# One attention stage of a transformer kernel: the value bias, two score banks and the order of side work are moved

## What was changed

The value bias is now added when the values are copied from PSUM, by eight additions of VectorE in place of one copy of ScalarE and one addition of GpSimd. All score tiles use banks 0 to 3, and the first waits for the values. The merged weights are made ahead of the turned tokens, on VectorE and TensorE. The FiLM products of the first 128 rows are done between the scores of tiles 0, 1 and 2, and those of the other 64 rows in one piece ahead of the next stage's turned tokens. The output of batch 0 is turned two units earlier. ScalarE casts the experts' weights after the last exponential.

```diff
--- before.py
+++ after.py
@@ -994,7 +994,6 @@
     rA, oA = (sb(n, [P, 2, S]) for n in ("rA", "oA"))
     low_in, lowb_in, U_turned, lowW_made, lowW_copied, low_up, lowv_made, vA_made = (flag(n) for n in (
         "low_in", "lowb_in", "U_turned", "lowW_made", "lowW_copied", "low_up", "lowv_made", "vA_made"))
-    x_biased = flag("x_biased")
     lowq_scaled, qk_made = flag("lowq_scaled"), [flag(f"qk_made{m}") for m in range(2)]
     mA_zero, pick_made, sA_scored, mA_made, mA_turned, mT_made, sT_made, pA_made, oA_made, oA_divided, oA_turned, xA_added = (
         flag(n) for n in ("mA_zero", "pick_made", "sA_scored", "mA_made", "mA_turned", "mT_made", "sT_made", "pA_made",
@@ -1024,16 +1023,10 @@
         pool.wait_ge(*mask_in.at(16))
         pool.wait_ge(*mA_zero.at(1))
         mrow_made.up(pool.tensor_scalar(mrow[:, :], m8[:, :], 1e18, -1e18, ALU.mult, ALU.add))
-
-        pool.wait_ge(*lowb_in.at(48))
-        pool.wait_ge(*ln_made.at(4 * 2))
-        x_biased.up(pool.tensor_tensor(x[:, :, :], x[:, :, :], lowbv[:, :, :].to_broadcast([P, NT, D]), ALU.add))
         for e in range(WB):
             expert_low(e)
 
     def low_tensor():
-        pe.wait_ge(*ln_made.at(4 * 2))
-        turn_tensor(tokens_of(xn))
 
         pe.wait_ge(*low_in.at(16 * 6))
         for k, c in enumerate("qkv"):
@@ -1044,6 +1037,8 @@
                     t = pe.matmul(bank[r, 2, (2 * k + m) * DA:(2 * k + m + 1) * DA], Vn[c][r, m, :], UT[c][r, m, :],
                                   start=True, stop=True)
         lowW_made.up(t)
+        pe.wait_ge(*ln_made.at(4 * 2))
+        turn_tensor(tokens_of(xn))
         pe.wait_ge(*lowW_copied.at(1))
         for m in range(2):
             pe.wait_ge(*xT_made.at(5 + m))
@@ -1062,18 +1057,14 @@
 
 
         def scores(i):
-            b0 = 0 if i else 4
-            if i == 0:
-                for m in range(2):
-                    pe.wait_ge(*qk_made[m].at(2))
-            elif i == 1:
-                pe.wait_ge(*vA_made.at(1))
-            else:
+            if i:
                 pe.wait_ge(*mA_made.at(i))
             for m in range(2):
+                if i == 0:
+                    pe.wait_ge(*qk_made[m].at(2))
                 for h in range(4):
                     r = slice(h * DA, (h + 1) * DA)
-                    t = pe.matmul(bank[:, b0 + h, m * S:(m + 1) * S], qk["q"][r, m, i * P:(i + 1) * P],
+                    t = pe.matmul(bank[:, h, m * S:(m + 1) * S], qk["q"][r, m, i * P:(i + 1) * P],
                                   qk["k"][r, m, i // 2 * S:(i // 2 + 1) * S], start=True, stop=True)
             sA_scored.up(t)
 
@@ -1125,20 +1116,24 @@
                     t = pe.transpose(bank[:, 0, (2 * i + m) * P:(2 * i + m + 1) * P], oA[:, m, i * P:(i + 1) * P], ident[:, :])
             oA_turned.up(t)
 
-        scores(0)
-        scores(1)
         pe.wait_ge(*wv_in.at(32))
         pe.wait_ge(*gate_in.at(16))
-        pe.wait_ge(*mA_made.at(1))
+        pe.wait_ge(*qk_made[0].at(1))
         for kt in range(2):
-            pe.transpose(bank[:, 5, kt * DC:kt * DC + P], wv1[:, kt * P:(kt + 1) * P], ident[:, :])
-            pe.transpose(bank[:, 5, kt * DC + P:(kt + 1) * DC], wv2[:, kt * P:(kt + 1) * P], ident[0:DCM, 0:DCM])
-            t = pe.transpose(bank[:, 5, 2 * DC + kt * NE:2 * DC + (kt + 1) * NE], gwr[:, kt * P:(kt + 1) * P], ident[0:NE, 0:NE])
+            pe.transpose(bank[:, 4, kt * DC:kt * DC + P], wv1[:, kt * P:(kt + 1) * P], ident[:, :])
+            pe.transpose(bank[:, 4, kt * DC + P:(kt + 1) * DC], wv2[:, kt * P:(kt + 1) * P], ident[0:DCM, 0:DCM])
+            t = pe.transpose(bank[:, 4, 2 * DC + kt * NE:2 * DC + (kt + 1) * NE], gwr[:, kt * P:(kt + 1) * P], ident[0:NE, 0:NE])
         wv_turned.up(t)
-        turn_maxima(0, 4)
+        pe.wait_ge(*vA_made.at(NT))
+        scores(0)
+        film_products(0, 6, (0,))
+        scores(1)
+        film_products(0, 6, (1,))
         scores(2)
         pe.wait_ge(*wvT_made.at(2))
+        turn_maxima(0, 4)
         key_scores(0)
+        pe.wait_ge(*wvf_copied.at(2))
         key_scores(1)
         scores(3)
         key_scores(2)
@@ -1148,19 +1143,18 @@
         key_scores(4)
         weigh(0, 1)
         key_scores(5)
+        turn_out(0)
         key_scores(6)
         key_scores(7)
-        turn_out(0)
         weigh(1, 0)
         weigh(1, 1)
-        film_products(0, 6)
         turn_out(1)
 
     def low_scalar():
         norm_scalar(1)
-        turn_scalar(2)
         act.wait_ge(*lowW_made.at(1))
         lowW_copied.up(act.copy(lowW[:, :, :, :].rearrange("p c m d -> p (c m d)"), bank[:, 2, 0:6 * DA]))
+        turn_scalar(2)
         for k in range(2):
             act.wait_ge(*low_up.at(2 + k + 1))
             if k == 0:
@@ -1170,12 +1164,13 @@
                                           scale=float(DA) ** -0.5))
             else:
                 qk_made[1].up(act.activation(qk["k"][:, 1, :], bank[:, 7, :], ACT.Identity, bias=lowb[:, 1, 1:2]))
-        act.wait_ge(*lowv_made.at(NT))
-        vA_made.up(act.copy(vA[:, :, :, :].rearrange("p i (m h) d -> p h (i m) d", m=2),
-                            bank[:, 0:4, 0:S].rearrange("p h (n d) -> p h n d", d=DA)))
         act.wait_ge(*wv_turned.at(1))
-        wvT_made.up(act.copy(wvT[:, :, :].rearrange("p k c -> p (k c)"), bank[:, 5, 0:2 * DC]))
-        wvT_made.up(act.copy(gwT[:, :, :].rearrange("p a b -> p (a b)"), bank[:, 5, 2 * DC:2 * DC + 2 * NE]))
+        wvT_made.up(act.copy(wvT[:, :, :].rearrange("p k c -> p (k c)"), bank[:, 4, 0:2 * DC]))
+        wvT_made.up(act.copy(gwT[:, :, :].rearrange("p a b -> p (a b)"), bank[:, 4, 2 * DC:2 * DC + 2 * NE]))
+
+        for k in range(2):
+            act.wait_ge(*wvf_made.at(k + 1))
+            wvf_copied.up(act.copy(wvf1[:, k, :], bank[:, 6 + k, :]))
 
         def copy_maxima(b, at):
             act.wait_ge(*mA_turned.at(b + 1))
@@ -1190,25 +1185,19 @@
                                       bank[:, at:at + 2, :].rearrange("p h n -> p (h n)"), ACT.Exp))
 
         copy_maxima(0, 4)
-        for u in range(4):
+        for u in range(8):
+            if u == 3:
+                copy_maxima(1, 3)
             exps(u)
-        expert_high(0)
-        expert_high(1)
-        copy_maxima(1, 3)
-        for u in range(4, 8):
-            exps(u)
-            if u < 6:
-                expert_high(u - 2)
-        for k in range(2):
-            act.wait_ge(*wvf_made.at(k + 1))
-            wvf_copied.up(act.copy(wvf1[:, k, :], bank[:, 6 + k, :]))
+        for e in range(WB):
+            expert_high(e)
 
     def low_vector():
         norm_stats(x)
-        norm_apply(xn, x)
         dve.wait_ge(*low_in.at(16 * 6))
         for c in "qkv":
             U_turned.up(dve.transpose(UT[c][:, :, :].rearrange("p m d -> p (m d)"), Un[c][:, :, :].rearrange("p m r -> p (m r)")))
+        norm_apply(xn, x)
         vec.wait()
         vec.then(dve.tensor_reduce(pick2[:, :], ident[:, :].rearrange("p (h r) -> p r h", h=4)[:, 0:2, :], AX.X, ALU.add))
         pick_made.up(dve.tensor_copy(pick[:, :, :], pick2[:, :].rearrange("p (m a) -> p m a", a=1).to_broadcast([P, 2, P])))
@@ -1219,11 +1208,18 @@
             dve.wait_ge(*low_up.at(k + 1))
             qk_made[0].up(dve.tensor_scalar(qk[c][:, 0, :], bank[:, 4 + k, :], float(DA) ** -0.5 if c == "q" else 1.0,
                                             lowb[:, k, 0:1], ALU.mult, ALU.add))
+        dve.wait_ge(*lowv_made.at(NT))
+        for i in range(NT):
+            for m in range(2):
+                at = (2 * i + m) * DA
+                t = dve.tensor_tensor(vA[:, i, 4 * m:4 * m + 4, :], bank[:, 0:4, at:at + DA],
+                                      lowbv[:, 0, m * P:(m + 1) * P].rearrange("p (h d) -> p h d", h=4), ALU.add)
+            vA_made.up(t)
+
         def maxima(i):
             dve.wait_ge(*sA_scored.at(i + 1))
             mA_made.up(dve.tensor_reduce(mA[:, i, :].rearrange("p (h r) -> p h r", h=4)[:, :, 0:2],
-                                         bank[:, 0 if i else 4:4 if i else 8, :].rearrange("p h (m k) -> p h m k", m=2),
-                                         AX.X, ALU.max, negate=True))
+                                         bank[:, 0:4, :].rearrange("p h (m k) -> p h m k", m=2), AX.X, ALU.max, negate=True))
 
         def divide(b):
             for m in range(2):
@@ -1242,7 +1238,6 @@
         dve.wait_ge(*mA_zero.at(1))
         for i in range(NT):
             maxima(i)
-        dve.wait_ge(*x_biased.at(1))
         for b in range(2):
             divide(b)
             add_out(b)
@@ -1282,10 +1277,9 @@
         sp.wait_ge(*wvf_stored.at(32))
 
     def moe_tensor():
-        film_products(1, 4, (0,))
+        film_products(1, 4)
         pe.wait_ge(*ln_made.at(4 * 3))
         turn_tensor(tokens_of(xn))
-        film_products(1, 4, (1,))
         pe.wait_ge(*xT_made.at(8))
         for i in range(NT):
             for kt in range(2):
@@ -1337,17 +1331,13 @@
 
     def moe_scalar():
         norm_scalar(2)
-
-        def copy_film(k):
```

(4 more changed lines are left out.)

## The program it belongs to

```python
def _L0_attn_ref(x, Uq, Vq, bq, Uk, Vk, bk, Uv, Vv, bv):
    B, S, D, H, R = (8, 256, 256, 8, 32)
    DH = D // H

    def _lowrank(xh, U, V, b):
        t = jnp.einsum('bshd,hrd->bshr', xh, V)
        return jnp.einsum('bshr,hdr->bshd', t, U) + b
    b_, s_, _ = x.shape
    xh = x.reshape(b_, s_, H, DH)
    q = _lowrank(xh, Uq, Vq, bq)
    k = _lowrank(xh, Uk, Vk, bk)
    v = _lowrank(xh, Uv, Vv, bv)
    scores = jnp.einsum('bqhd,bkhd->bhqk', q, k) / DH ** 0.5
    attn = jax.nn.softmax(scores, axis=-1)
    out = jnp.einsum('bhqk,bkhd->bqhd', attn, v)
    return out.reshape(b_, s_, D)
...
x = x + _L0_attn_ref(_layernorm(x, axis=-1), L0_attn_Uq, ...)
x = x + _L0_ffn_ref(_layernorm(x, axis=-1), L0_ffn_gate_w, L0_ffn_w1, L0_ffn_w3, L0_ffn_w2)
```

## The kernel as it stood

| what | us |
|---|---|
| three runs, median (lowest to highest) | 1134.62 (1131.23 to 1138.91) |
| the profiled execution, its own time | 1138.91 |
| its span in the trace | 1137.6 |
| attention stage, first to last instruction | 538.5 to 590.1 |
| expert stage: norm to the first expert product | 590.5 to 599.1 |
| normalized tiles made (VectorE), before | 541.07 to 542.45 |
| query and key products (TensorE), before | 545.71 to 550.13 |
| value products (TensorE), before | 550.06 to 552.05 |
| scores of tile 0 (TensorE), before | 551.87 to 552.99 |
| busy in the whole span: TensorE, VectorE, ScalarE, GpSimd | 951.6, 840.6, 649.2, 297.8 |
| granted TensorE clock, 552 to 560, 560 to 568, 568 to 600 | 0.85, 0.72, 1.00 |
| granted TensorE clock, 608 to 716 (experts) | 0.87 |

### Profiler output for the unedited kernel

The page is one execution under the profiler, slowest core; times in us unless marked ns, Lnnn a source line. Parts: engine busy times, 40 slices in busy tenths (PEclk is TensorE's granted clock), DMA queues, the critical chain, the costliest instruction groups (busy, mean ns, idle before and its releaser), DMA issues. The chain is left out here.

```text
span 1137.6 us, 20939 instructions
## 1 busy us (share of the span) xinstructions
PE 951.6 (84%) x7724; PEld 591.3 (52%) x7724; DVE 840.6 (74%) x1742; ACT 649.2 (57%) x1048; POOL 297.8 (26%) x314
## 2 busy tenths in 40 slices
PE   5997859999999999997889989157888888987585
PEld 5976724444444444443548875133555556634353
DVE  4775678999999989951457976998888884266447
ACT  3442306788878878885345425069999997202111
POOL 1000088899600000000023521006473631000010
PEclk9999957999999999998799996567799988997798
DMA  5867651322223222200412228002362236830000
GB/s 177 308 236 275 236 138 50 82 77 75 78 76 83 78 78 74 77 13 3 112 43 84 71 70 212 1 1 61 110 171 84 65 98 203 193 119 1 0 1 19
DMA packets 99321, 111.84 MB, mean 98 GB/s; under 512 B 26658, under 2 KB 75730, under 8 KB 99218
## 3 DMA queue, kind: packets, MB, share of 16 engines
q1 hardware_dynamic: 96802, 109.50, 32.7%
q10 hardware_dynamic: 2416, 0.99, 0.4%
HBM read 80.95 MB, written 29.43 MB: 97 GB/s over the span
## 5 line engine op out<-in xcount | busy, mean ns | idle before, releaser
L835 ACT ACTIVATE pT<-bank 128x512 f32<-128x512 f32 x512 | 278.4, 597 | 96.7 <-PE bank L752 75.8
L857 DVE TENSOR_REDUCE rmax<-bank 128x2 f32<-128x1024 f32 x256 | 307.3, 1222 | 29.7 <-PE bank L720 28.8
L764 PE MATMUL bank<-pT,V 128*17 128x256 f32 x2048 | 162.3, 389 | 4.7 <-ACT oT L841 4.6
L1736 PE MATMUL bank<-K1s,qs 97*128 97x512 f32 x256 | 117.4, 561 | 54.4 <-ACT below L1845 36.6
L752 PEld LDWEIGHTS bank<-qs,ks 49*128 49x128 f32 x1024 | 78.3, 188 | 113.5 <-ACT pT L835 100.0
L2000 POOL TENSOR_TENSOR total<-total,work 128x1024 f32<-128x1024 f32 x40 | 94.8, 2379 | 159.5 <-ACT work L1854 158.6
L752 PE MATMUL bank<-qs,ks 49*128 49x256 f32 x1024 | 130.8, 334 | 2.3 <-ACT pT L835 0.5
L720 PE MATMUL bank<-ks,qs 49*128 49x512 f32 x512 | 111.3, 430 | 16.9 <-DMA ks<-k_parts_d 9.7
L1736 PEld LDWEIGHTS bank<-K1s,qs 97*128 97x128 f32 x256 | 55.0, 227 | 69.5 <-ACT below L1845 38.0
L1906 DVE MAX8 cand<-work 128x8 f32<-128x128 f32 x384 | 76.5, 279 | 0.0
L764 PEld LDWEIGHTS bank<-pT,V 128*17 128x17 f32 x2048 | 34.5, 95 | 63.8 <-ACT pT L835 42.0
(11 more groups left out here) (463 smaller groups left out, 1829.4 us busy)
## 6 DMA issues: line engine op xcount, KB each, us to landing
k_parts_d<-kparts SPq DMA_DIRECT2D x48, 512.0 KB
ks<-k_parts_d SPq DMA_DIRECT2D x381, 64.0 KB, 2.2
K1s<-k_parts_d SPq DMA_DIRECT2D x96, 128.0 KB
cn<-in_ctx SPq DMA_DIRECT2D x32, 384.0 KB, 3.6
cx<-in_ctx SPq DMA_DIRECT2D x16, 384.0 KB, 5.2
w<-in_L_ffn_w SPq DMA_DIRECT2D x32, 128.0 KB, 2.4
w2e<-in_L_ffn_w SPq DMA_DIRECT2D x16, 128.0 KB, 2.7
W<-in_L_xattn_W SPq DMA_DIRECT2D x2, 1024.0 KB, 7.4
```

The lines of the kernel that those rows point to most:

```text
L764: t = pe.matmul(bank[32 * c:32 * c + VW, 7, a * S:(a + 1) * S], V[:, b * NCH + 4 * g + c, h, :], pT[:, (at + 2 * (c // 2) + a) % 8, c % 2 ...
L835: p_made.up(act.activation(pT[:, at % 8, :], bank[:, 4 + at % 3, :], ACT.Exp))
L857: max_read.up(dve.tensor_reduce(rmax[p % 2][:, :, qt, c], bank[:, b0:b0 + 2, :], AX.X, ALU.max))
L1736: m = pe.matmul(bank[:, b0 + c, :], qs1[0:NROW1, b * H1 + h, q], K1s[h][0:NROW1, keys], start=True, stop=(what == "new"))
```

## Forecast, written ahead of the run

The prediction took the order of a chain of short steps between two barriers as the bound, no engine being full: 4.1 us later barrier minus 0.6 in the expert stage, 3.5 us on 1134.6, giving 1138.1 us, range 1133 to 1143.

## Timing with the edit

Change in run time: +0.66%.

| what | before | after |
|---|---|---|
| median of 8 runs, us | 1132.59 | 1140.83 |
| lowest to highest | 1127.23 to 1139.34 | 1137.20 to 1143.46 |
| profiled execution, its own time (span) | 1138.91 (1137.6) | 1143.01 (1141.7) |

The ratio after to before is 1.0066, with a 95% interval of 1.0038 to 1.0096: 4.3 to 10.9 us slower. The profiled execution of before was one of its slower ones, so the two spans differ by 4.1 us only.

What follows compares the result with a forecast made beforehand.

Steps and rivals of the forecast that it cites:

- The query products 1.1 us later: Start of the attention stage: transposed weights wait for a DMA with normalizing behind them, so query products come 1.1 us later.
- Eight additions, 2.0 us, first maxima 3.4 us late: Attention stage: tile 0's scores wait for eight value additions, 2.0 us; with the later start, first maxima begin about 3.4 us late.
- Scores and reductions alternate, 1.1 us each time: Attention stage maxima: with one set of banks, scores and reductions alternate, 1.1 us each time, FiLM products filling TensorE's gaps.
- Without casts between exponentials units 4 and 5 no longer wait: Attention stage exponentials: with ScalarE's casts moved out from between them, units 4 and 5 no longer wait; no separate size given.
- The last exponential 4.3 us later: Attention stage: the last exponential was expected to end at 585.6 instead of 581.28 us, 4.3 us later.
- GpSimd needs 8.0 us and ends the stage: End of attention stage: GpSimd's low parts take 8.0 us, reaching the barrier near 594.2 us, 4.1 us later than before.
- 0.6 us comes back in the expert stage: Expert stage: the 1.93 us FiLM half leaves the place between turned tokens and logits; it hid 1.3 us, so 0.6 returns.
- The strongest case on the other side: Shifted start costs the expert stage its clock: 108 us at 0.87 becomes about 122 at 0.77, time 1150 us; slower by over 1%: 4%.

## Looking back

### Why the prediction was right or wrong

The prediction was 1138 us, 1133 to 1143, slightly slower and within 1% with a chance of 94%. Measured were 1140.83 us and a ratio of 1.0066. The range, the direction and the 1% held; the size, 3.5 us forecast against 7.5 us (1132.59 x 0.0066), was half of what came, and one step had the wrong sign. That 1140.83 lies as near to 1138 as it does is in part luck: the sum started from 1134.6 us, the median of three runs, and the kernel before has 1132.59 in eight.

The main cause of the slowdown is the new order at three places, and no single one of them. Undoing the three together (normalizing ahead of the weight transposes, the casts between the exponentials, the expert stage's FiLM products in halves) brought the ratio to the kernel before from 1.0066 (1.0038 to 1.0096) to 1.0001 (0.9978 to 1.0024), with the rest of the change kept. How it divides is read from single traces. From the start of the attention stage to the stage behind the experts, the changed kernel's trace has 6.35 us more:

- The casts after the last exponential and the new start, up to the barrier: 2.05 us together (54.69 us with both, and TensorE kept busy to the barrier; 52.64 with all three places undone). GpSimd subtracts until 594.50 us, after the residual addition has ended at 592.86, and holds the barrier. Undone singly they are worth more than that in sum: with the casts alone back between the exponentials the stage took 53.10 us instead of 54.69, 1.59 us less; with the old start alone, 53.45, 1.24 us less.
- From the barrier to the first expert product: 0.84 us (9.75 against 8.91). The eight FiLM instructions ran in one piece there, and most of them at 1.2 GHz.
- The first 36 expert products, ahead of which the FiLM products came in one piece: 1.54 us, all of it clock. In four traces with one piece they took 10.18 to 10.19 us at a granted clock of 0.83, in four with halves 8.64 to 8.65 at 1.00. Putting back the halves alone changed it.
- 0.97 us is left when all three are undone, and 0.95 us (55.64 against 54.69 us, and 54.56 with the halves alone put back) belongs to that one execution: there the FiLM products between the first scores fell into a stretch of low clock, 3.61 us, where three other kernels with the same start had 1.98 to 1.99.

Point by point:

- "The query products 1.1 us later": they started 1.22 us later, so the wait for the DMA was sized right. What was missing is that they would also run slower. They took 5.37 to 5.52 us at a granted clock of 0.65 to 0.67 in four traces with the new start, 4.35 to 4.42 us at 0.81 to 0.83 in three with the old, and 4.73 at 0.76 in a fourth. TensorE idled 6.27 us ahead of its first work of the stage, 5.39 before the change, and the granted clock was 0.50 until 11.9 us into the stage instead of 8.8. They ended 2.2 us late.
- "Eight additions, 2.0 us, first maxima 3.4 us late": the additions took 1.68 us, the maxima began 4.16 us late, the excess being the slow products.
- "Scores and reductions alternate, 1.1 us each time": this added nothing up to the last tile. The first reduction began 4.16 us late and the last 4.13 us (31.60 against 27.47 us into the stage).
- "Without casts between exponentials units 4 and 5 no longer wait": in the old order that was worth 0.8 us (the last exponential at 41.92 us of the stage instead of 42.73, with the late casts alone), in the new one nothing (46.06 and 46.07 us without and with casts between them).
- "The last exponential 4.3 us later": 47.01 against 42.73 us into the stage, 4.3 us in this trace, but 3.2 to 3.3 in two others of the same order of the stage. The number is luck in part: the alternation was put too high, the slow query products were left out, and this one execution had a stretch of low clock more.
- "GpSimd needs 8.0 us and ends the stage": right in mechanism. It took 7.69 us, because the last part of one subtraction overlaps the next. The barrier came 3.68 us later, forecast 4.1; in the two traces of the same order without the extra low clock it was 2.6 to 2.7. Late casts cost only where they make GpSimd the last engine: alone, in the kernel before, they cost nothing (ratio 0.9982, 0.9956 to 1.0007), since there the stage still ends with the residual addition. The slowness of the last engine is the other half: GpSimd takes 1.29 us for 128x512 differences, and VectorE 0.69 for such a difference, with one operand in PSUM, in the expert stage. The Trainium skill, "GPSIMD Engine Reference", section "Performance versus the Vector engine", has GpSimd 1.96 times slower in an elementwise addition; the rows here give 1.29 / 0.69 = 1.9, so the trace agrees.
- "0.6 us comes back in the expert stage": this step failed. It costed the FiLM products by their place alone. At full clock it is true to the tenth: with TensorE kept busy to the barrier by five idle products the first expert product came 8.07 us after it, against 8.63 before the change. But in the changed kernel the clock was 0.79 in that stretch and 0.83 in the next, and 1.12 + 1.55 = 2.7 us were lost instead.
- The strongest case on the other side, 108 us of experts that become about 122 us at a lower clock, named the right mechanism and the wrong extent. The clock was low in parts of the first 20 us of the stage, and 1.00 for the last 62.6 us in both traces. It also rested on a wrong label: the 0.87 of 608 to 716 us is a mean over two stages. In the trace of before the expert stage, to 670.4 us, ran at 1.00, and the stage behind it, to 716 us, at 0.69.

There is also the question why the FiLM products at the head of the expert stage, TensorE's first work behind the barrier, met the low clock. The kernel before has this at its barrier:

```profile
585.27 3.70 PE L977 MATMUL bank<-film,wvT 128*128 128x512 f32 x8
588.80 0.60 PE L1125 MATMUL bank<-ident,oA 128*128 128x128 f32 x4
590.67 1.90 PE L977 MATMUL bank<-film,wvT 128*64 128x512 f32 x4 [1.26 <-PEq L113]
```

In the changed kernel the first set of FiLM products left the tail of the attention stage, and TensorE idled 2.74 us ahead of its last transposes and 2.86 us at the barrier. The eight instructions took 5.56 us; with the casts back and only 1.26 us of idle at the barrier, still 5.23; with the second gap filled, 3.62. The kernel before has those 1.26 us of idle too, but 3.7 us of FiLM products in the tail in place of the first gap, and full clock. So neither gap decides it alone. The FiLM products behind the barrier began at the low clock in the five traces that had both gaps, and at full clock in the three where one of them was filled. That the products' move out of the tail is what costs the remaining 1 us is argued from these traces; it was not run by itself. The Trainium skill says in "TensorE: Matmul & The Clock Gate", section "HAM oscillation — how this bites in real kernels", that a wait can send the array back to the cold clock, so that the next piece of work starts cold; the trace agrees, 5.56 against 3.62 us for the same instructions.

The traces also differ behind the expert stage: from the next stage's normalization to its first finished queries it took 13.85 us before at a granted clock of 0.75, and 10.68 after at 1.00, which hides 3.2 us of the loss in the two profiled spans. All four traces with the FiLM products in one piece had 10.68 to 10.98 us there, the four with halves 11.04, 11.35, 13.85 and 14.39. So the later stage may return a part of what the one piece costs; no run here settles it, and the ratio with the halves alone put back, 1.0029 (1.0005 to 1.0053), overlaps the changed kernel's.

### What to carry to other kernels

Work that is off the critical path but inside a barrier still has a deadline: add up the slowest engine's side work from the moment it can start, and compare it with the last addition, here 8.3 us (586.22 to 594.50) against 6.6 us (to 592.86) from the end of the last exponential. A load that arrives late should not stand ahead of work in the same engine's queue that needs nothing from it. And side products on TensorE are best put where it would idle: taken out of such a gap they give back only the part that stuck out of it (here 0.56 of 1.93 us, at full clock), and may cost more than that in the products that follow.

### What the runs showed of the hardware

A short gap went with a low clock in work that came much later. The 36 expert products start 4.05 to 4.3 us after the FiLM products end and lost 1.55 us in all four traces where those came in one piece, whether TensorE had idled at the barrier for 0.70 or 2.86 us before. Between FiLM products and expert products stood only the transposes, a gap of 1.2 us and logits of 16 columns. With 1.9 us of FiLM products in that gap the 36 products took 8.64 us. Whether the gap counts, or the time since the last long products, these runs do not separate.

GpSimd's two subtractions of an expert took 1.29 and 0.73 us by their durations, but came every 1.91 us: the spans overlap by 0.1 us, so that a sum of durations was 0.3 us too long for four experts.
